# Next batch's stack at the head of a group, moments and weights amid the next group, third batch's routing in banks of its own

## The diff under test

- A stack group is transposed at the head of the group that follows instead of at its end; the first one of a batch goes ahead of the scores instead of behind them. ScalarE copies it first in the group.
- VectorE does the moments of a finished batch, and the weights of the routed one, inside the first group of the batch that follows, behind its first reduction. The second reduction of a group goes ahead of the placing of maxima, of the copies of x and logits and of the places.
- The third batch's x and logits use bank 1 instead of `misc`; its logits and ranks come later in the order of the last batch.
- The counts of dummy matmuls in the opening go from 4, 4, 2, 6 to 10, 10, 8, 10, with their weights and moving operand from different zeros (both stay 128 columns wide).
- ScalarE clears the pads, not GpSimd. GpSimd takes the third batch's inverse root ahead of its wait for the second batch's places.

```diff
--- before.py
+++ after.py
@@ -237,7 +237,8 @@
         def round_logits(r):
 
             lo, hi = ROUNDS[r]
-            return misc[:, SEQ:SEQ + (hi - lo) * EXPERTS].rearrange("p (t e) -> p t e", e=EXPERTS)
+            bank = banks[:, 1] if r == BATCH - 2 else misc
+            return bank[:, SEQ:SEQ + (hi - lo) * EXPERTS].rearrange("p (t e) -> p t e", e=EXPERTS)
 
         def round_ranks(r):
 
@@ -528,11 +529,11 @@
                                                max_nat[:, t].rearrange("p h r -> p (h r)"), ident)
                 last.then_inc(max_turned, 1)
 
-            def turn_x(r, at=0):
+            def turn_x(r, bank):
 
                 lo, hi = ROUNDS[r]
                 for t in range(lo, hi):
-                    last = nc.tensor.transpose(misc[:, at + (t - lo) * P:at + (t - lo + 1) * P],
+                    last = nc.tensor.transpose(bank[:, (t - lo) * P:(t - lo + 1) * P],
                                                xm[:, t, 0, 0:D], ident)
                 last.then_inc(x_turned, 1)
 
@@ -559,7 +560,7 @@
                         start=False, stop=t == hi - 1, skip_group_check=True)
                 last.then_inc(ranked, 1)
 
-            zeros_b = zeros[:, 0:P // 2].bitcast(BF16)
+            zeros_b = zeros[:, 0:P].bitcast(BF16)
 
             def keep_clock(count):
 
@@ -567,7 +568,7 @@
 
 
                 for _ in range(count):
-                    nc.tensor.matmul(banks[:, 4, SCORE_COLS:], zeros_b, zeros_b,
+                    nc.tensor.matmul(banks[:, 4, SCORE_COLS:], zeros_b[:, 0:P], zeros_b[:, P:],
                                      start=True, stop=True, skip_group_check=True)
 
 
@@ -590,19 +591,19 @@
             pe.wait_ge(max_done[0], 1)
             scores_for_maxima(1, 1, first_s1[1][1])
             pe.wait_ge(stack_kept, GROUPS)
-            keep_clock(4)
+            keep_clock(10)
             pe.wait_ge(max_split, 1)
             turn_max()
             pe.wait_ge(max_done[1], 1)
             scores_for_maxima(2, 0, first_s1[2][0])
-            keep_clock(4)
+            keep_clock(10)
             pe.wait_ge(max_done[0], 2)
             pe.wait_ge(q_max_ready, 1)
             scores_for_exp(0, 0)
-            keep_clock(2)
+            keep_clock(8)
             pe.wait_ge(max_split, 2)
             turn_max()
-            keep_clock(6)
+            keep_clock(10)
             pe.wait_ge(max_done[0], 3)
             scores_for_exp(0, 1)
 
@@ -612,6 +613,18 @@
                     n = 4 * b + g
 
                     more = [not last_one or g + ahead < GROUPS for ahead in range(4)]
+                    if n and (g == 0 or not last_one):
+                        pe.wait_ge(q_max_ready, n + 2)
+                        if g == 0 and b > 1:
+                            pe.wait_ge(ranks_kept, b - 1)
+                        if g == 1:
+                            pe.wait_ge(q_nat_ready, b + 2)
+                            pe.wait_ge(k_nat_ready, b + 2)
+                        if b and g == 2:
+                            pe.wait_ge(x_kept, b)
+                        if b and g == 3:
+                            pe.wait_ge(logits_kept, b)
+                        stack_group((g - 1) % GROUPS, misc)
                     if more[1]:
                         pe.wait_ge(q_max_ready, n + 2)
                         pe.wait_ge(exp_done[0], after(n + 1))
@@ -621,23 +634,21 @@
                             scores_for_both((g + 1) % GROUPS, 0, (g + 2) % GROUPS)
                         else:
                             scores_for_exp((g + 1) % GROUPS, 0)
-                    if not last_one and g == 1:
-                        pe.wait_ge(q_nat_ready, b + 2)
-                        pe.wait_ge(k_nat_ready, b + 2)
-                        stack_group(0, misc)
                     if more[1] and not more[3]:
                         pe.wait_ge(exp_done[1], after(n + 1))
                         scores_for_exp((g + 1) % GROUPS, 1)
-
-
-                    if last_one and g == 1:
-                        pe.wait_ge(x_kept, LAST)
-                        gate(LAST - 1)
                     if g % 2 == 0:
                         pe.wait_ge(pv_kept, after(2 * b + g // 2))
                     pe.wait_ge(v_ready, b + 1)
                     pe.wait_ge(exp_done[0], after(n + 1))
                     values(n, 0)
+                    if last_one and g == 1:
+                        pe.wait_ge(x_norm_ready, LAST)
+                        pe.wait_ge(max_done[1], GROUPS * BATCH)
+                        turn_x(LAST - 1, banks[:, 1])
+                    if last_one and g == 2:
+                        pe.wait_ge(chosen_ready, LAST)
+                        rank(LAST - 1)
                     if more[1] and more[3]:
                         pe.wait_ge(exp_done[1], after(n + 1))
                         pe.wait_ge(max_done[1], n + 3)
@@ -645,12 +656,10 @@
                         scores_for_both((g + 1) % GROUPS, 1, (g + 3) % GROUPS)
                     if more[2]:
                         pe.wait_ge(max_split, n + 3)
-                        pe.wait_ge(stack_kept, GROUPS * BATCH if last_one else n + 4)
-                        if last_one and g == 1:
-                            pe.wait_ge(logits_kept, LAST)
+                        pe.wait_ge(stack_kept, min(n + 4, GROUPS * BATCH))
                         if 0 < b < LAST and g == 1:
                             pe.wait_ge(x_norm_ready, b)
-                            turn_x(b - 1, SEQ)
+                            turn_x(b - 1, misc[:, SEQ:])
                         if 0 < b < LAST and g == 2:
                             gate(b - 1)
                         if 0 < b < LAST and g == 3:
@@ -659,23 +668,9 @@
                         turn_max()
                     pe.wait_ge(exp_done[1], after(n + 1))
                     values(n, 1)
-                    if not last_one and g:
-                        pe.wait_ge(q_max_ready, n + 3)
-                        if b and g == 1:
-                            pe.wait_ge(x_kept, b)
-                        if b and g == 2:
-                            pe.wait_ge(logits_kept, b)
-                        if b and g == 3:
-                            pe.wait_ge(ranks_kept, b)
-                        stack_group(g, misc)
                     if last_one and g == 1:
-                        pe.wait_ge(chosen_ready, LAST)
-                        pe.wait_ge(max_done[1], GROUPS * BATCH)
-                        rank(LAST - 1)
-                    if last_one and g == 0:
-                        pe.wait_ge(q_max_ready, n + 3)
-                        pe.wait_ge(x_norm_ready, LAST)
-                        turn_x(LAST - 1)
+                        pe.wait_ge(x_kept, LAST)
+                        gate(LAST - 1)
 
             def turn_slots(t):
 
@@ -743,7 +738,7 @@
             pe.wait_ge(table_ready, 1)
             up(0)
             pe.wait_ge(x_norm_ready, BATCH)
-            turn_x(LAST)
+            turn_x(LAST, misc)
             turn_slots(1)
             pe.wait_ge(x_kept, BATCH)
             gate(LAST)
@@ -814,6 +809,10 @@
             for g, bank in enumerate((misc, banks[:, 2], banks[:, 3], banks[:, 4])):
                 keep_stack(g, bank, g + 1)
 
+            act.wait_ge(pool_chain, 1)
+            nc.scalar.activation(pads[:], zeros[:, 0:1].unsqueeze(2).broadcast_to([P, PADS, ROW]),
+                                 ACT.Copy).then_inc(pads_zeroed, 1)
+
             for half in range(2):
                 exponentials(0, half, 0)
 
@@ -846,6 +845,8 @@
 
                 for g in range(GROUPS):
                     n = 4 * b + g
+                    if n and (g == 0 or not last_one):
+                        keep_stack((g - 1) % GROUPS, misc, n + GROUPS)
                     if last_one and g == GROUPS - 1:
                         nc.scalar.activation(unused_silu[:], nothing[:], ACT.Silu)
                     else:
@@ -855,22 +856,20 @@
                         exponentials(g + 1, 1, n + 1)
                     if b and g == 0:
                         normalised(b - 1)
+                    if last_one and g == 1:
+                        keep_x(LAST - 1, banks[:, 1])
                     if g % 2:
                         keep_sums(b, g // 2)
-                    if last_one and g == 0:
-                        keep_x(LAST - 1)
-                    if not last_one:
-                        keep_stack(g, misc, n + GROUPS + 1)
                     if 0 < b < LAST and g == 3:
                         gate_exponentials(b - 1)
-                    if last_one and g == 1:
+                    if last_one and g == 2:
                         gate_exponentials(LAST - 1)
 
-            def keep_x(r):
+            def keep_x(r, bank):
 
                 act.wait_ge(x_turned, r + 1)
                 lo, hi = ROUNDS[r]
-                nc.scalar.activation(xt[:, lo * P:hi * P], misc[:, 0:(hi - lo) * P],
+                nc.scalar.activation(xt[:, lo * P:hi * P], bank[:, 0:(hi - lo) * P],
```

(49 more changed lines are left out.)

## The computation

```python
x = x + _L0_xattn_ref(_layernorm(x, axis=-1), ctx_1024, ctx_1024)
x = x + _L0_ffn_ref(_layernorm(x, axis=-1), L0_ffn_gate_w, L0_ffn_gate_b, L0_ffn_w1, L0_ffn_w3, L0_ffn_w2)

# attention: q (4, 256, 128), k = v = ctx, 16 heads of 8
scores = jnp.einsum('bhtd,bhsd->bhts', qh, kh) / jnp.sqrt(jnp.float32(dh))
attn = jax.nn.softmax(scores + bias[None], axis=-1)
out = jnp.einsum('bhts,bhsd->bhtd', attn, vh)

# experts: 1024 tokens, 8 experts, 2 for each token
logits = x @ gate_w + gate_b
probs = jax.nn.softmax(logits.astype(jnp.float32), axis=-1)
top_w, top_idx = jax.lax.top_k(probs, TOP_K)
top_w = top_w / jnp.sum(top_w, axis=-1, keepdims=True)
h = jax.nn.silu(jnp.einsum('td,edf->tef', x, w1)) * jnp.einsum('td,edf->tef', x, w3)
out_e = jnp.einsum('tef,efd->ted', h, w2)
out = jnp.einsum('ted,te->td', out_e, combine)
```

## Baseline

| what | before |
| --- | --- |
| median of 3 runs | 213.85 us (213.31 to 214.43) |
| profiled execution: time, span | 213.13 us, 211.3 us |
| mean granted TensorE clock | 0.943 |
| busy: TensorE, VectorE, ScalarE, GpSimd | 183.8, 112.0, 68.9, 55.8 us |
| chain that ended last: TensorE, VectorE, issue, DMA | 64%, 14%, 8%, 7% |
| TensorE busy in 20.5 to 38 us (17.5 us) | 16.86 us |
| TensorE busy in 38 to 74 us (36 us) | 30.99 us |
| TensorE busy in 74 to 98 us (24 us) | 21.75 us |
| six dummies at 18.31 us, their piece of the chain | 0.64 us |
| granted clock in 14 to 20.5, in 110 to 130 us | 0.52, 0.75 |

### One profiled run, no edit

How to read it: one execution, slowest core, us unless ns; L and a number is a source line. 1 busy time by engine, 2 the same in 40 slices (tenths; PEclk the granted TensorE clock), 3 DMA queues, 4 the chain that set the end, 5 groups by cost and what they waited for, 6 DMA issues and landing times.

```text
span 211.3 us, 4746 instructions
## 1 busy us (share of the span) xinstructions
PE 183.8 (87%) x1647; PEld 164.5 (78%) x1647; DVE 112.0 (53%) x394; ACT 68.9 (33%) x127; POOL 55.8 (26%) x74
## 2 busy tenths in 40 slices
PE   7779899978998689988799199949999999999981
PEld 7646788857886578877589089839689999999981
DVE  3996556675667756677384406811033333333525
ACT  3313444445434254344351017111132233333200
POOL 2582000070001670005315100741213333333400
PEclk9985999999999999999999856985999999999999
DMA  6100000799999980000105337138987788740044
GB/s 204 49 25 25 2 3 0 169 193 173 197 178 259 273 283 9 3 0 16 63 5 167 108 87 252 41 98 281 273 253 233 242 241 240 247 145 28 12 155 159
DMA packets 28695, 28.47 MB, mean 135 GB/s; under 512 B 2224, under 2 KB 24368, under 8 KB 28672
## 3 DMA queue, kind: packets, MB, share of 16 engines
q1 hardware_dynamic: 27344, 25.26, 47.8%
q0 software_dynamic: 1184, 2.45, 3.3%
q10 hardware_dynamic: 144, 0.46, 0.6%
HBM read 18.98 MB, written 8.78 MB: 131 GB/s over the span
## 4 chain that ended last, share of the span: by engine, by line
PE 64%; DVE 14%; issue 8%; DMA 7%; POOL 3%; another core or an unknown queue 2%; ACT 0%; SPq 0%; DVEq 0%; POOLq 0%
PE banks L695 19%; PE banks L728 9%; PE banks L450 7%; PE banks L516 5%; PE banks L476 4%; PE banks L520 4%; PE banks L518 4%; PE banks L527 3%; PE banks L443 2%; DMA slots<-xm,place_i 2%; DVE neg_max L1132 2%; DMA y_all<-results 2%; DVE tokens L1098 2%; PE banks L570 1%
## 5 line engine op out<-in xcount | busy, mean ns | idle before, releaser
L695 PE MATMUL banks<-xst,w_up 128*128 128x128 f32 x368 | 50.1, 295 | 4.3 <-issue 3.9
L695 PEld LDWEIGHTS banks<-xst,w_up 128*128 128x128 f32 x368 | 47.7, 210 | 5.5 <-issue 5.5
L811 ACT ACTIVATE probs<-banks 128x768 f32<-128x768 f32 x32 | 25.8, 810 | 36.4 <-PE banks L483 36.4
L1401 DVE TENSOR_TENSOR hid<-silu,banks 128x512 f32<-128x512 f32 x23 | 15.8, 687 | 35.4 <-PE banks L695 15.4
L1040 POOL DMA_INDIRECT results<-y,xs x21 | 20.5, 978 | 43.1 <-DVE y L1407 42.5
L450 PE MATMUL banks<-cb 128*128 128x256 bf16 x128 | 21.2, 283 | 8.5 <-DVE neg_max L1132 4.2
L728 PE MATMUL banks<-w_down,hid 128*128 x184 | 25.4, 283 | 1.2 <-DVE y L1407 1.2
L516 PE MATMUL banks<-v_nat,probs 128*128 128x128 f32 x128 | 25.9, 284 | 0.0
L901 ACT ACTIVATE silu<-banks 128x512 f32<-128x512 f32 x23 | 13.7, 597 | 35.5 <-PE banks L695 16.8
L520 PE MATMUL banks<-v_nat,probs 128*128 128x128 f32 x128 | 24.7, 275 | 0.0
L518 PE MATMUL banks<-v_nat,probs 128*128 128x128 f32 x128 | 24.7, 275 | 0.0
(11 more groups left out here) (136 smaller groups left out, 250.1 us busy)
## 6 DMA issues: line engine op xcount, KB each, us to landing
w_up<-in_up SPq DMA_DIRECT2D x23, 512.0 KB
slots<-pads SPq DMA_DIRECT2D x8, 524.0 KB, 12.4
w_down<-in_L_ffn_w SPq DMA_DIRECT2D x8, 256.0 KB
xs<-slots SPq DMA_DIRECT2D x23, 65.5 KB, 1.9
results<-zeros SPq DMA_DIRECT2D x1, 1024.0 KB
y_all<-results SPq DMA_DIRECT2D x4, 256.0 KB, 4.0
k_in<-in_ctx SPq DMA_DIRECT2D x4, 128.0 KB, 2.8
token_no<-in_every_token SPq DMA_DIRECT2D x1, 512.0 KB
```

The source lines that it names most:

```text
L695: last = nc.tensor.matmul(ps[:, j * P:(j + 1) * P], w_up[t % UP_BUFFERS][:, m * FFN + j * P:m * FFN + (j + 1) * P], xst[t % 2][:], start=T ...
L811: nc.scalar.activation(probs[g % 2][half][:], s2[half][:, :, 0:SCORE_COLS], ACT.Exp)\
L1401: nc.vector.tensor_tensor(hid[t % 2][:], silu[t % 2][:], u_ps[t % 2], ALU.mult)\
```

## Expected

TensorE was taken as the limit through mid-attention, except where VectorE is late with row maxima. Terms: 3.0 + 1.3 + 0.6 + 0.8 - 1.2 = 4.5 us, less 0.4 for overlap, 4.1; predicted 209.7 us, range 207.3 to 212.7.

## Timing with the edit

The kernel now needs 2.4% less time.

| | before | after |
| --- | --- | --- |
| median | 212.86 us (211.59 to 214.43, 10 runs) | 208.20 us (206.41 to 209.02, 10 runs) |
| ratio after / before | | 0.976, 95% interval 0.972 to 0.980 |
| profiled execution: time, span | 213.13, 211.3 us | 206.25, 204.5 us |
| mean granted clock of that execution | 0.943 | 0.983 |

The kernel is faster by 2.4%: about 5.0 us by the ratio, 4.7 us by the medians. The profiled execution flatters the change. A reading of the two traces alone would give 6.8 us.

A forecast was written before the change was run, and what follows sets the result against it.

The forecast's parts named there:

- the opening: Start of the kernel: pads moved to ScalarE and more dummy matmuls, counted together as a gain of 0.8 us.
- the pads: At the start, GpSimd's clear (1.74 us) lies on VectorE's reduction; moving it to ScalarE should free about 1 us.
- the price of the dummies: At the start, sixteen more dummies cost 1.7 us at the low clock, or under 0.9 if it stays up.
- The moments ahead of a reduction: At three batch boundaries, putting the reduction first takes most of 1.05 us off the path each: 3.0 us.
- The second reduction ahead of placing and routing: In the two routed batches, slot arithmetic, weights and copies of x and logits no longer precede a reduction: 1.3 us together.
- The first batch's hole: In the first batch, copying the first stack ahead of the scores, with reduction ahead of placing, fills a 0.6 us hole.
- The charge of 1.2 us for the later ranks: Third batch's logits and ranks come half a group later on TensorE, and its last scatter gates the experts: 1.2 us lost.
- The experts' stage keeps its length: The experts' stage after attention was to start earlier without changing its length; no gain of its own was counted.

The follow-up runs named there:

- opening alone: Kernel before with only the pads cleared on ScalarE and the longer dummies (10, 10, 8, 10): 212.39 us, ratio to before 0.977.
- body alone: Changed kernel with pads on GpSimd and dummies 4, 4, 2, 6 as before: 213.65 us, ratio to before 0.987.

## Review

### Why the prediction was right in its sum and off in most of its terms

The forecast was 209.7 us from a base of 213.85, a gain of 4.1 us; measured were 208.2 us against 212.86, a ratio of 0.976 (0.972 to 0.980), a gain of 4.7 us by the medians. Direction and range held. The sizes of most terms did not, and they offset each other: in that the sum was lucky.

**The larger part of the gain: TensorE's clock in the opening.** Before, the granted clock was 0.52 (mostly the level of 1.2 GHz) from 14 to 20.5 us, after short idle times, the last of 1.07 us from 13.17 to 14.24. With more dummies it stays at 1.00 (2.4 GHz) there. With the dummies of before put back into the changed kernel (their number and operands, nothing else), it took 210.58 us instead of 205.93 on the same chip: 4.7 us, where the whole change gave 8.0 on that chip by the medians. On another chip the opening alone gave 4.5 us and the rest alone 3.2. The prediction gave the opening 0.8 us, 1 us for the pads less the price of the dummies (which it counted as 16 more; they are 22), and put nothing down for work that would run faster: it took half clock from one trace, as a stretch that ends at 20.5 us. In three kernels with the old dummies half clock lay over 18 to 25 or 16 to 27 us, on work where TensorE hardly waits (6.86 to 7.50 of 7.5 us busy), and the third placing of maxima (there is one for each group of heads) came 2.9 to 4 us later than with the new ones. In the only trace of the kernel before it came just 0.8 us later than after the change; whether other executions of the kernel before lose more there is not shown. The Trainium skill, page "TensorE: Matmul & The Clock Gate", section "What's actually happening", says that the clock gate follows how busy the array has been. The traces agree: with the old dummies in the changed kernel TensorE was busy for 2.50 of 4.00 us just before the clock fell, and with the new ones, at a clock of 1.00 throughout, for 5.67 of 6.5 us.

**The pads.** GpSimd's clear did hold VectorE up: the normalisation of two tiles took 2.70 us beside it and takes 1.03 without, and the stretched reduction (1.89 us, now 0.41) was queued behind that. But no gain is shown from this by itself. With only the pads moved, the kernel took 217.16 us where before took 216.87 (four executions, 213.51 to 220.01), and the third placing came at 25.63 us instead of 24.20, because half clock then began later and lay between the second placing and the third.

**The moments ahead of a reduction, forecast at 3.0 us.** This term was too large for what it describes. "Most of the 1.05 us leaves the path at each boundary" followed one of two waits. With moments and weights put back, TensorE's hole at the first boundary is 1.53 us instead of 0.51, but the next placing is only 0.4 us later, at the third boundary 0.7. In their new place they stand ahead of the group's second reduction, on which the next group waits as well. What the whole kernel loses is not settled: with them put back it took 213.95 us (before on that chip: 216.87) and 211.35 us (before: 215.57), ratios of the medians of 0.987 and 0.980, where the changed kernel had 0.978 and 0.963. A loss anywhere from nothing to some 3 us fits that.

**The second reduction ahead of placing and routing, forecast at 1.3 us.** This is the second real source. Put back behind that work, together with the low queries and the choice of experts, the kernel took 209.95 us instead of 205.93 (ratios 0.992 and 0.972); between executions with the same mean clock it is about 2.5 us. VectorE used to idle for 1.0 to 1.8 us in many groups until the maxima were turned and then did placing, copy and reduction in a row. The reduction needs only the scores, and now fills that gap. The rest of the 4.0 us goes with the clock: most executions with the reduction put back had a mean clock of 0.951 to 0.967, half of the changed kernel's had 0.983.

**The first batch's hole, forecast at 0.6 us,** came out: from the third placing to the fourth, the kernel before takes 6.07 us and the changed one 5.38. With the reduction put back it is 5.68, so 0.3 us of it are the reduction's and 0.4 are left for the stack's new place, which was not tested alone.

**Attention as a whole.** The three gains forecast for it, 3.0, 1.3 and 0.6, make 4.9 us; from the third placing to the fifteenth the two traces differ by 3.6 us (75.08 and 71.48). With the charge of 1.2 for its end the forecast is 3.7 us. Measured, the changed kernel with the opening of before took 3.2 us less than the kernel before, and between executions with like mean clock the changed kernel with the old dummies was 2 to 5 us shorter than the kernel before (207.3 us against 209.6 to 211.8 at 0.965 and 0.966; 208.2 and 208.3 against 212.2 to 213.2 at 0.949). So this part of the sum has about the right size, with too much on the moments and too little on the reduction.

**The charge of 1.2 us for the later ranks** was not shown. The gain of 4.4 us at the fifteenth placing was 3.0 at the third batch's scatter, and in that trace the ranks waited 1.6 us behind values (choice ready at 102.6, ranks at 104.24 us). But with the ranks put first the kernel took 207.25 us against 205.93, no gain.

**"The experts' stage keeps its length"** was wrong for this pair of traces: from the first transposed slots to the sixth, 29.8 us before and 25.8 after. Four other traces, of the changed kernel and of variants, had 25.7 to 26.0, with no second stretch at half clock; five that had one took 28.1 to 29.0. What decides whether it occurs was not found: ScalarE stands still for 5.2 to 5.7 us just ahead of it in all eleven traces.

**Do the parts add up?** Opening alone gave 4.5 us and body alone 3.2 on one chip, 7.7 together; the whole gave 8.0 on the second chip and 4.7 on the chip of the first measurement, all by the medians. The kernel before varies by 2% between chips and executions (medians of 212.86 to 216.87 us), so this stays open.

### What to carry to other kernels

Where TensorE's granted clock drops in a stretch with short waits, look at what comes behind the stretch. Here half clock outlasted the waits and was paid in the dense work after them, and 22 dummy matmuls more were worth 4.7 us. When one engine has several pieces of work per group, put first the piece whose inputs are ready first, and after moving a piece look which wait it now stands ahead of. Judge clock effects by several executions, each with its mean clock, and not by one profile, and look at the mean clocks of the base as well before reading a ratio.

### What the runs showed of the hardware that was not expected

VectorE and ScalarE stood still for 2 to 7 us one to four times in every trace, at about the same instructions, ended by nothing in the profile ("remote"). Timeline lines of the kernel before with only its opening changed, then the window behind the first stall:

```profile
80.97 0.42 DVE L1155 TENSOR_TENSOR q_max_t<-banks,qk_t 128x256 fp32r<-128x256 f32 x1 [3.95 <-remote]
105.92 0.42 DVE L1133 TENSOR_REDUCE neg_max<-banks 128x2 f32<-128x256 f32 x1 [3.37 <-remote]
141.39 0.60 ACT L905 ACTIVATE silu<-banks 128x512 f32<-128x512 f32 x1 [5.64 <-remote]
```

```profile
82.00:88.00 6.00, 5.59 (x43) 4.40 (x43) 2.78 (x9) 1.65 (x3) 0.00 (x0) 0.72 0.00 1
```

Behind this stall of 3.95 us TensorE's clock fell (0.72 in the window), so it cost more than its own length. Behind the one of 3.37 us at 105.92 it stayed at 1.00. The cause of the stalls is not shown.

GpSimd work slows some VectorE operations and not others. At the first boundary the attention quotient with two inputs from on-chip memory took 0.82 us beside GpSimd's key work (41.06 us in the kernel with the moments back); at the second boundary of the same kernel, where that work came later, it took 0.29 us (65.35). A reduction from the accumulation banks took 0.42 us beside GpSimd's key work as well (14.22 us in the kernel before). The Trainium skill, page "SBUF — State Buffer", section "SBUF: two separate sides", gives this rule: the pair of ports shared with GpSimd is locked by VectorE operations in a fast mode, or with two inputs there while GpSimd's operation reads that memory. These rows agree.
